# Routing from the top indices alone, softmax shares after the counting, one-based places

## What was changed

The mask now comes straight from the two index comparisons; the shares are computed afterwards, behind the counting, as the exponentials of the logits times the mask, divided by their sum. In layer 1 the softmax no longer stands in front of the choice. Places start at one, so that zero means "not in this list", and the table of numbers is read one element further on. The split of the nodes' low halves is ordered anew, and the first gather's share matmuls (`slot_rows`) move behind the whole gather and into another PSUM bank.

```diff
@@ choose(f)
                 ch.link(V.tensor_copy(top_f[:, :, :], top_i[:, :, :]))
-                if f == 0:
-                    V.tensor_tensor(rsum[:, :], top[:, :, 1], top[:, :, 0], ALU.subtract).then_inc(rt_logit, 1)
-                    dve.wait_ge(rt_exp, 1)
-                    ch.link(V.tensor_scalar(rsum[:, :], tw[:, :, 1], 1.0, None, ALU.add))
-                    ch.link(V.reciprocal(tw[:, :, 0], rsum[:, :]))
-                    ch.link(V.tensor_tensor(tw[:, :, 1], tw[:, :, 1], tw[:, :, 0], ALU.mult))
-                else:
-                    ch.link(V.tensor_copy(tw[:, :, :], top[:, :, 0:2]))
                 ch.link(V.tensor_tensor(pick[:, :, :, :], bc(bc(iota_e[:, 0:NE], 1, T), 1, 2),
                                         bc(top_f[:, :, 0:2].rearrange("p t r -> p r t"), 3, NE), ALU.is_equal))
-                ch.link(V.tensor_tensor(pick[:, :, :, :], pick[:, :, :, :],
-                                        bc(tw[:, :, :].rearrange("p t r -> p r t"), 3, NE), ALU.mult))
-                ch.link(V.tensor_tensor(comb[:, :, :], pick[:, 0, :, :], pick[:, 1, :, :], ALU.add))
-
-                V.tensor_scalar(chosen[:, :, :], comb[:, :, :], 0.0, None, ALU.not_equal).then_inc(comb_ready, 1)
+                V.tensor_tensor(chosen[:, :, :], pick[:, 0, :, :], pick[:, 1, :, :], ALU.add).then_inc(comb_ready, 1)
                 dve.wait_ge(comb_ready, f + 1)
+
+            def weights(f):
+
+                dve.wait_ge(rt_exp, f + 1)
+                new = combp[:, :, 0:NE]
+                if f == 0:
+                    ch.link(V.tensor_tensor(new, logit[:, :, :], chosen[:, :, :], ALU.mult))
+                    ch.link(V.tensor_reduce(rsum[:, :], new, AX_X, ALU.add))
+                    ch.link(V.reciprocal(rsum[:, :], rsum[:, :]))
+                else:
+                    ch.link(V.tensor_reduce(rsum[:, :], logit[:, :, :], AX_X, ALU.add))
+                    ch.add(V.tensor_tensor(new, logit[:, :, :], chosen[:, :, :], ALU.mult))
+                    ch.link(V.reciprocal(rsum[:, :], rsum[:, :]))
+                ch.link(V.tensor_tensor(new, new, bc(rsum[:, :], 2, NE), ALU.mult))
@@ places(f)
                 dve.wait_ge(moe_tables, 6)
-                node_lo(f, 1, 3)
+                V.tensor_tensor(logit[:, :, :], logit[:, :, :], bc(top[:, :, 0], 2, NE), ALU.subtract).then_inc(rt_logit, 1)
+                node_lo(f, 1, 2)
                 dve.wait_ge(place_psum, f + 1)
                 counts = pb[2][:, 2 * T * NE:3 * T * NE].rearrange("p (t e) -> p t e", t=T)
-                ch.link(V.scalar_tensor_tensor(place[:, :, :], counts, 1.0, chosen[:, :, :], ALU.add, ALU.mult))
-                ch.link(V.tensor_scalar(placep[:, :, 0:NE], place[:, :, :], 1.0, None, ALU.subtract))
+                ch.link(V.scalar_tensor_tensor(placep[:, :, 0:NE], counts, 1.0, chosen[:, :, :], ALU.add, ALU.mult))
                 to_slots(ex[f], 0)
-                ch.link(V.tensor_copy(combp[:, :, 0:NE], comb[:, :, :]))
+                node_lo(f, 2, T)
+                weights(f)
                 split_shares(0, NE, ch)
                 to_aux(ex[f], 0)
-                node_lo(f, 3, T)
@@ to_slots(x, e)
-                    ins = V.tensor_scalar(x.to_slot[:, t, 0:n], iota_n[:, o:o + n], place_at(x, t, e), None,
+                    ins = V.tensor_scalar(x.to_slot[:, t, 0:n], iota_n[:, o + 1:o + 1 + n], place_at(x, t, e), None,
@@ layer 1, between logits(1) and choose(1)
-            for t in range(T):
-                ch.link(V.tensor_reduce(rmax[:, t:t + 1], logit[:, t, :], AX_X, ALU.max))
-            V.tensor_tensor(logit[:, :, :], logit[:, :, :], bc(rmax[:, :], 2, NE), ALU.subtract).then_inc(rt_logit, 1)
-            dve.wait_ge(rt_exp, 2)
-            ch.link(V.tensor_reduce(rsum[:, :], logit[:, :, :], AX_X, ALU.add))
-            ch.link(V.reciprocal(rsum[:, :], rsum[:, :]))
-            ch.link(V.tensor_tensor(logit[:, :, :], logit[:, :, :], bc(rsum[:, :], 2, NE), ALU.mult))
@@ slot_rows(x, e, first) on TensorE
                 pe.wait_ge(x.aux_ready, e + 1)
+                if first:
+                    pe.wait_ge(x.xghi, 1)
@@ gather(x, g, first) on TensorE
-                        if part == 1 and k == 2:
+                        if part == 1 and k == 2 and not first:
                             slot_rows(x, g)
...
+                if first:
+                    slot_rows(x, g, True)
```

More of the change, by code:

```diff
@@ L230, in build_network @@
         rsum = sb("rsum", [P, T], F32)
-        rmax = sb("rmax", [P, T], F32)
         top = sb("top", [P, T, 8], F32)
@@ L234, in build_network @@
         top_f = sb("top_f", [P, T, 8], F32)
-        tw = sb("tw", [P, T, 2], F32)
         pick = sb("pick", [P, 2, T, NE], F32)
-        comb = sb("comb", [P, T, NE], F32)
         chosen = sb("chosen", [P, T, NE], F16)
-        place = sb("place", [P, T, NE], F32)
         before_me = sb("before_me", [P, P], F16)
@@ L546, in bc, with slot_bank @@
             return u.to_broadcast(shape)
-        def slot_bank(s, n):
-            return pb[7][0:n, 504 + 4 * s:508 + 4 * s]
+        def slot_bank(s, n, first=False):
+            return pb[4 if first else 7][0:n, 504 + 4 * s:508 + 4 * s]
         def at_slot(p, s, n):
@@ L979, in _ @@
             act.wait_ge(rt_logit, 2)
-            nc.scalar.activation(tw[:, :, 1], rsum[:, :], ACT.Exp).then_inc(rt_exp, 1)
+            nc.scalar.activation(logit[:, :, :], logit[:, :, :], ACT.Exp).then_inc(rt_exp, 1)
             nc.scalar.activation(unused[:, :], neg_half[:, :], ACT.Gelu_apprx_sigmoid)
@@ L1570, in list_shares @@
             def list_shares(f):
-                lc[f].link(V.tensor_tensor(xsel[:, :, :, :], bc(comb[:, :, :], 2, MORE), bc(is_xe[:, :, :], 1, T),
+                lc[f].link(V.tensor_tensor(xsel[:, :, :, :], bc(combp[:, :, 0:NE], 2, MORE), bc(is_xe[:, :, :], 1, T),
                                         ALU.mult))
@@ L1612, in gathered_lo, with slots_of @@
                         .then_inc(x.xglo, 1)
-            def slots_of(x, e):
+            def slots_of(x, e, first=False):
                 dve.wait_ge(x.slots_psum, e + 1)
@@ L1619, in slots_of @@
                     ins = V.tensor_reduce(slots[0:n, bass.ds(e, 1), s, :].rearrange("p e c -> p (e c)"),
-                                          slot_bank(s, n).rearrange("p (a c) -> p c a", a=2), AX_X, ALU.add)
+                                          slot_bank(s, n, first).rearrange("p (a c) -> p c a", a=2), AX_X, ALU.add)
                 ins.then_inc(x.slots_ready, 1)
@@ L1694, in experts @@
                 gathered_lo(x, 0, 0)
-                slots_of(x, 0)
+                slots_of(x, 0, True)
                 for e in range(x.base):
@@ L2097, in positions, with slot_rows @@
                 last.then_inc(place_psum, 1)
-            def slot_rows(x, e):
+            def slot_rows(x, e, first=False):
                 pe.wait_ge(x.aux_ready, e + 1)
+                if first:
+                    pe.wait_ge(x.xghi, 1)
                 for s, n in x.tiles(e):
                     for t in range(T):
-                        last = MM(slot_bank(s, n), x.to_slot[:, t, P * s:P * s + n],
+                        last = MM(slot_bank(s, n, first), x.to_slot[:, t, P * s:P * s + n],
                                   aux[:, t, :, :].rearrange("p a c -> p (a c)"), start=t == 0, stop=t == T - 1)
```

## The computation

```python
# expert layer 0
logits = x @ router_w + router_b
top_w, sel = jax.lax.top_k(logits, 2)
top_w = jax.nn.softmax(top_w, axis=-1)            # shares over the two chosen
tok_w = zeros((T, E)).at[arange(T)[:, None], sel].add(top_w)
...
# expert layer 1
logits = xf @ Wr.T + br
probs = jax.nn.softmax(logits, axis=-1)           # shares over all eight
top2_prob, top2_idx = jax.lax.top_k(probs, 2)
comb = zeros((n, e)).at[arange(n)[:, None], top2_idx].add(top2_prob)
y = einsum('ne,end->nd', comb, o)
```

## Where the time went without the edit

| what | value |
|---|---|
| time, median of 3 runs (lowest to highest) | 661.36 us (659.85 to 661.51) |
| span of the profiled execution | 658.5 us |
| TensorE busy | 603.8 us, 92% |
| VectorE busy | 512.6 us, 78% |
| ScalarE busy | 337.2 us, 51% |
| share of the chain that ended last: TensorE, VectorE, issue, ScalarE | 64%, 16%, 8%, 6% |

### One profiled run, no edit

How to read it: one execution, slowest core, us unless ns; L and a number is a source line. 1 busy time by engine, 2 the same in 40 slices (tenths; PEclk the granted TensorE clock), 3 DMA queues, 4 the chain that set the end, 5 groups by cost and what they waited for, 6 DMA issues and landing times.

```text
span 658.5 us, 19983 instructions
## 1 busy us (share of the span) xinstructions
PE 603.8 (92%) x7713; PEld 468.6 (71%) x7713; DVE 512.6 (78%) x1183; ACT 337.2 (51%) x628; POOL 113.8 (17%) x207
## 2 busy tenths in 40 slices
PE   6999999989779998989998699999988999999975
PEld 3646999975469988989986344444445898899973
DVE  6698999966789999999983585455566988969863
ACT  3542000013257887988873452223033988879871
POOL 2000000000152034323141100000003032325330
PEclk8999999998999998999999799999998999999998
DMA  8903000000669999999814930000023796969834
GB/s 292 340 1 130 3 2 3 2 4 1 223 256 334 325 326 308 325 336 328 302 20 112 379 137 0 1 0 1 1 96 143 238 345 191 367 171 378 246 106 144
DMA packets 34473, 113.90 MB, mean 173 GB/s; under 512 B 5032, under 2 KB 5624, under 8 KB 34240
## 3 DMA queue, kind: packets, MB, share of 16 engines
q1 hardware_dynamic: 29616, 107.20, 45.0%
q0 software_dynamic: 2400, 4.05, 4.2%
q10 hardware_dynamic: 2352, 1.23, 0.8%
HBM read 104.22 MB, written 8.24 MB: 171 GB/s over the span
## 4 chain that ended last, share of the span: by engine, by line
PE 64%; DVE 16%; issue 8%; ACT 6%; DMA 3%; POOL 1%; POOLq 0%; SPq 0%; ACTq 0%; DVEq 0%
PE pb L1857 11%; PE pb L1858 11%; PE pb L1859 11%; PE pb L1987 9%; DVE r_split L1180 8%; PE pb L2125 4%; ACT r_split L873 3%; PE pb L1877 3%; PE pb L1980 2%; PE pb L1981 2%; PE pb L2158 2%; PE pb L2160 2%; PE pb L2159 2%; DMA x_dram<-r_work,rows_i 1%; DVE r_work L1666 1%
## 5 line engine op out<-in xcount | busy, mean ns | idle before, releaser
L1857 PE MATMUL pb<-r_work,r_split 128*128 128x144 f16 (+9 forms) x800 | 143.7, 223 | 14.1 <-DVE r_work L1679 4.7
L1180 DVE SCALAR_TENSOR_TENSOR r_split<-r_stage,r_split 128x1024 f16<-128x1024 f32 (+1 forms) x104 | 142.5, 1384 | 15.9 <-ACT r_split L873 15.2
L1859 PE MATMUL pb<-r_work,r_split 128*128 128x144 f16 (+9 forms) x800 | 143.8, 224 | 0.0
L1858 PE MATMUL pb<-r_work,r_split 128*128 128x144 f16 (+9 forms) x800 | 143.8, 224 | 0.0
L873 ACT ACTIVATE r_split<-r_stage 128x1024 f16<-128x1024 f32 (+1 forms) x104 | 121.8, 1188 | 13.9 <-PE pb L2160 12.2
L2158 PE MATMUL pb<-r_work,r_split 128*128 128x64 f16 (+9 forms) x544 | 98.8, 223 | 5.1 <-DVE r_work L1666 2.4
L2159 PE MATMUL pb<-r_work,r_split 128*128 128x64 f16 (+9 forms) x544 | 98.8, 223 | 0.0
L2160 PE MATMUL pb<-r_work,r_split 128*128 128x64 f16 (+9 forms) x544 | 98.8, 223 | 0.0
L1857 PEld LDWEIGHTS pb<-r_work,r_split 128*128 128x128 f16 x800 | 78.1, 99 | 19.3 <-issue 8.7
L1987 PE MATMUL pb<-r_work 128*128 128x256 f16 x512 | 84.5, 274 | 1.0 <-issue 1.0
L1980 PE MATMUL pb<-r_work 128*128 128x64 f16 x512 | 83.9, 193 | 0.1
(11 more groups left out here) (303 smaller groups left out, 1244.7 us busy)
## 6 DMA issues: line engine op xcount, KB each, us to landing
r_stage<-in_chunks SPq DMA_DIRECT2D x72, 512.0 KB, 5.6
r_stage<-in_chunks SPq DMA_DIRECT2D x32, 768.0 KB, 5.8
r_gnn<-in_chunks SPq DMA_DIRECT2D x32, 768.0 KB, 7.1
r_gnn<-in_cheb_lin SPq DMA_DIRECT2D x3, 1024.0 KB, 9.0
x_dram<-x_sb SPq DMA_DIRECT2D x12, 256.0 KB, 6.4
r_split<-in_cheb_lin SPq DMA_DIRECT2D x3, 1024.0 KB, 16.2
x_sb<-x_dram SPq DMA_DIRECT2D x8, 256.0 KB, 4.2
x_sb<-in_x SPq DMA_DIRECT2D x4, 256.0 KB, 3.6
```

The costliest lines, as they stand in the source:

```text
L1180: V.scalar_tensor_tensor(x.lo(g), x.stage(g), W_SCALE, x.hi(g), ALU.mult, ALU.subtract)\
L1857: MM(o, sh, mh, start=start, stop=False)
L1858: MM(o, sh, ml, start=False, stop=False)
L1859: return MM(o, sl, mh, start=False, stop=stop)
```

## Forecast, written ahead of the run

The prediction took the serial routing ahead of each expert stage, where TensorE waits for VectorE's lists, as what the change acts on. Added to the old kernel's time, +0.1 and +0.35 us, together +0.45, gave 661.8 us, between 659.7 and 663.4.

## Timing with the edit

Change in run time: -0.36%.

The changed kernel takes 657.98 us in the median of 20 runs, the kernel before 659.92 us in 20 runs among them: a ratio of 0.9964, with a 95% interval of 0.9947 to 0.9982. That is 0.36%, or 2.4 us, faster (the two medians alone lie 1.94 us apart). One execution of the changed kernel took 1022.03 us at a granted clock of 0.556, which is a slow state, and the ratio leaves it out.

A forecast was written before the change was run, and what follows sets the result against it.

The forecast's parts named there:

- the sum of the two routings: Routing ahead of both expert stages: +0.1 us in layer 0, +0.35 in layer 1, together +0.45 us, 0.07%: no change.
- the second half of the forecast's first paragraph: Whole kernel: the change acts on the two routing stretches; the two expert stages, some 150 us each, are untouched.
- The filler matmuls hold the earlier masks back: Ahead of the counts: TensorE's filler keeps its length, so masks 1.5 and 2.6 us earlier only make VectorE wait longer.
- Place, VectorE's first instruction on the counts, 0.55 us sooner in layer 1: Layer 1 routing: one lower-half split (0.65 us) fewer between masks and counts; place starts at 498.27 instead of 498.82.
- The longer chain behind the counts: VectorE, counts to first expert matmul's copy: +1.1 us each layer, leaving +0.1 in layer 0, +0.35 in layer 1.
- Ranking later, so weight loads later, the forecast's way to slower: End of VectorE's chain: ranking 1.1 and 0.5 us later, loads never catch up, kernel 663.8 us; slower had chance 0.18.

## Looking back

### Why the prediction missed

The forecast was 661.8 us, no change, by the sum of the two routings. The kernel became 0.36% faster (657.98 against 659.92 us, ratio 0.9964, interval 0.9947 to 0.9982). Of the 3.8 us between forecast and measurement, 1.4 are the base: the forecast stood on 661.36 us, the median of three runs, and twenty gave 659.92. From that base the same sum gives 660.4 us, still 2.4 too much. The routing was read nearly right; the main cause of the gain lay in a stage that the forecast called untouched.

- **The main cause.** The change makes VectorE's program 11 instructions shorter up to the experts of layer 1. A pause of 0.24 us thereby no longer falls ahead of one instruction in a late pass of those experts, the weighing of rows that GpSimd then scatters to DRAM. The first scatter is issued in 1.63 instead of 2.61 us, the next in 2.30 instead of 2.62 us, ScalarE waits 0.47 instead of 2.52 us for them to land, and that stretch of the chain shrinks by 2.0 us (17.77 to 15.79). It was shown without any change of the routing: the old kernel with two idle memsets added to VectorE's program lost the pause and took 658.95 against 660.99 us, a ratio of 0.9974 (0.9951 to 0.9996); with four it was 0.9977 (0.9949 to 1.0005). In the trace it was shown the other way round as well: the changed kernel with eleven memsets got the pause and the long issues back. Its time, 0.9987 (0.9959 to 1.0016), shows no gain, but does not exclude one. Over all eight traces the way from the instruction ahead of the weighing to the end of the experts took 34.39 to 34.83 us with the pause and 32.81 to 33.44 us without it, 1.6 us less in the mean, and the two groups do not overlap.
- **The step that failed** is the second half of the forecast's first paragraph, that the change acts on the routing alone and that the rest is untouched. The instructions of the expert stage are the same, but they stand elsewhere in VectorE's program, and one of them sat on the chain with 0.24 us of pause ahead of it and a race with GpSimd behind it. The forecast put all of that at nothing; the runs show some 1.6 us there. The pause was visible in the trace of before, as an idle time released by nothing but "issue" (time in which the engine waits for nothing that the profile shows). That an edit would move it could hardly be read from that one trace.
- **The filler matmuls hold the earlier masks back: right.** The masks came 1.5 and 2.6 us sooner, and VectorE waited 2.5 us for the counts instead. With the filler cut from 11 and 15 matmuls to 3 and 7 the changed kernel took 652.28 us, 0.988 of the kernel before, and the first expert matmul came 4.7 us sooner in the two layers together; the old kernel with the same cut stayed at 1.0003.
- **Place, VectorE's first instruction on the counts, 0.55 us sooner in layer 1: right**, 5.28 instead of 5.83 us after the logits.
- **The longer chain behind the counts: too dear by 0.45 us.** It was to grow by 1.1 us, of which +0.1 us was to remain in layer 0 and +0.35 us in layer 1. From place to the ranking's last instruction it grew by 1.05 and 0.94 us, so its size was nearly right. Measured in the two traces from the logits to the first expert matmul it was 10.10 against 10.14 and 9.82 against 9.77 us, together nothing. In layer 1 the first of the two copies that release that matmul starts 0.4 us later, but both run back to back, where the second had waited 0.25 us for TensorE: the forecast looked at the first copy alone.
- **Ranking later, so weight loads later, the forecast's way to slower: the delay came, a cost did not show.** The ranking's last instruction started 1.06 and 0.39 us later after the logits, and the experts of layer 0 took 168.29 against 168.23 us. Nor were the shifted reads of the number table slower: four of them took 0.76 us in layer 0 and 0.68 us in layer 1, before and after.

What stays open is whether the routing gives anything of its own. The change measures 0.9964, the pause moved alone 0.9974 and 0.9977, and the change with the pause restored 0.9987; the 0.1% between them is within the intervals. The traces with the long filler hint at some tenths: the first expert matmul came 9.77, 10.25 and 10.27 us after the logits of layer 1 with that layer's old routing, and 9.82, 9.81 and 9.39 us with the new one. The granted clock tells them apart: where it stood at 0.50 from 8.0 to 10.5 us after the logits, the old routing took 10.25 and 10.27 us and the new one 9.81; where it stood at 0.94 and 1.00 there, they took 9.77 and 9.82. So the new routing may give some 0.4 us in executions in which the lower clock falls there; these are single traces.

### What to carry to other kernels

Look in the trace for idle time that is put down to "issue" on an engine inside the chain of waits: it can belong to a position in that engine's program, and an edit ahead of it, here even two idle instructions, can remove it. A difference of a few tenths of a per cent is therefore not evidence for the edit's own reason until the same edit has been tried with the position restored, as was done here with eleven memsets. And where a filler keeps TensorE busy ahead of a wait, as here, making the awaited work faster gives little or nothing until the filler is cut with it: here the cut brought the ratio from 0.9964 to 0.988, twice what the change alone gave.

### What the hardware showed that was not expected

- **A pause bound to a place in the program.** VectorE idled 0.24 us ahead of the same instruction in three traces, and not at all there in five traces in which the instruction stood 2 or 4 places later or 8 or 11 places earlier. It came back at the old place, but it was never seen at another: the moved programs show no such pause ahead of any instruction nearby. The Trainium skill, "Runtime: NRT & Kernel Launch", section "Instruction fetch mechanics", says that an engine streams its program in blocks of 256 instructions, and that the cost of crossing a block's edge is mostly hidden. The trace would agree with an edge that was not hidden and cost 0.24 us; that the pause is such an edge no run here shows.
- **A scatter's issue that depends on who starts first.** GpSimd's issue of the first indirect scatter took 1.63 us where it began 0.20 us ahead of a VectorE instruction with two inputs in SBUF, and 2.61 us where it began 0.12 us behind it; nothing lay between in any of the eight traces. All eleven scatters of this pass that began in the course of such an instruction of 1.23 us ended 1.48 to 1.51 us after its end, and the next pass's scatter, which began beside none, took 1.49 us. The Trainium skill, "SBUF — State Buffer", section "SBUF: two separate sides", says that VectorE and GpSimd share a pair of ports as an exclusive lock, that a VectorE instruction with two inputs in SBUF needs it only against a GpSimd instruction that reads SBUF, and that whichever starts first holds it for the whole instruction while the other is blocked. The trace agrees for the scatter, whose issue is longer by what was left of VectorE's instruction. It does not for VectorE: its instruction took 1.22 to 1.23 us whichever had started first, and began 0.02 us after ScalarE's release in both cases. Which port is contended no run here shows.
- **The landing of the same scatter varies.** From the start of the second scatter's issue to its landing it took 8.86 to 9.66 us in the five traces without the pause, and ScalarE's wait for it 0.26 to 1.05 us. A delay of some tenths ahead of it can be hidden or doubled by that.
